# Edge features loaded four quads ahead in a graph attention layer

**Profiler page.** How to read it: one execution, slowest core, us unless ns; L and a number is a source line. 1 busy time by engine, 2 the same in 40 slices (tenths; PEclk the granted TensorE clock), 3 DMA queues, 4 the chain that set the end, 5 groups by cost and what they waited for, 6 DMA issues and landing times.

```text
span 752.3 us, 20326 instructions
## 1 busy us (share of the span) xinstructions
PE 616.5 (82%) x5192; PEld 557.4 (74%) x5192; DVE 552.6 (73%) x2680; ACT 481.2 (64%) x1396; POOL 491.9 (65%) x481
## 2 busy tenths in 40 slices
PE   4156799988898899899989998898999899996830
PEld 2055698878888789788878887887988788885730
DVE  4423599999777688788868878787687688889740
ACT  0012328777777578777858777776778587785661
POOL 1777777777777777777777777777767767600001
PEclk9557999999999899999989999999999999998655
DMA  0467535565565565566655565565556556532110
GB/s 15 57 126 120 117 83 127 137 150 129 131 134 142 115 144 139 130 155 135 152 132 126 134 146 141 133 153 132 126 126 155 131 123 143 135 96 50 39 48 22
DMA packets 201340, 88.92 MB, mean 118 GB/s; under 512 B 80867, under 2 KB 193847, under 8 KB 201240
## 3 DMA queue, kind: packets, MB, share of 16 engines
q1 hardware_dynamic: 186200, 72.57, 39.2%
q0 software_dynamic: 15040, 15.40, 11.9%
HBM read 62.01 MB, written 25.92 MB: 117 GB/s over the span
## 4 chain that ended last, share of the span: by engine, by line
PE 75%; issue 8%; DVE 6%; ACT 3%; POOL 3%; DMA 3%; SPq 0%; ACTq 0%; POOLq 0%; DVEq 0%
PE bank L800 15%; PE bank L804 13%; PE bank L749 13%; PE bank L754 11%; PE bank L787 8%; PE bank L791 6%; PE bank L797 5%; POOL v_sb L578 2%; ACT out_sb L675 2%; DMA v_sb<-in_x,src_now 2%; PE bank L765 1%; DVE stats L1235 1%; PE bank L729 1%; DMA win_src_i<-in_src,start_i 1%; PE bank L779 1%
## 5 line engine op out<-in xcount | busy, mean ns | idle before, releaser
L578 POOL DMA_INDIRECT v_sb<-in_x,src_now x448 | 469.2, 1047 | 143.6 <-issue 134.1
L675 ACT ACTIVATE out_sb<-r_sb,shift,rstd 112x64 f32<-112x64 f32 x896 | 308.0, 429 | 7.1 <-DVE shift L1187 7.1
L804 PE MATMUL bank<-y,hot 128*112 128x128 f32 x896 | 180.4, 285 | 12.2 <-DVE y L1201 12.0
L800 PE MATMUL bank<-node_w,xt_sb 128*112 128x128 f32 x896 | 189.5, 295 | 0.0
L654 ACT COPY vt_sb<-bank 96x512 f32<-96x512 f32 x112 | 65.1, 581 | 171.4 <-PE bank L791 171.4
L800 PEld LDWEIGHTS bank<-node_w,xt_sb 128*112 128x112 f32 x896 | 133.7, 185 | 26.7 <-issue 26.7
L1235 DVE BATCH_NORM_STATS2 stats<-r_sb 112x6 f32<-112x64 f32 x896 | 147.0, 206 | 1.1
L804 PEld LDWEIGHTS bank<-y,hot 128*112 128x112 f32 x896 | 135.8, 187 | 13.6 <-DVE y L1201 13.5
L749 PE MATMUL bank<-edge_w,vt_sb 96*128 96x128 f32 x896 | 124.6, 284 | 9.9 <-ACT xt_sb L656 9.9
L749 PEld LDWEIGHTS bank<-edge_w,vt_sb 96*128 96x128 f32 x896 | 114.2, 200 | 12.4 <-ACT xt_sb L656 12.4
L1218 DVE SCALAR_TENSOR_TENSOR r_sb<-bank,x_sb 112x512 f32<-112x512 f32 x112 | 76.8, 686 | 62.1 <-ACT out_sb L675 48.0
(11 more groups left out here) (237 smaller groups left out, 575.1 us busy)
## 6 DMA issues: line engine op xcount, KB each, us to landing
x_sb<-in_x SPq DMA_DIRECT2D x111, 224.0 KB, 3.1
out<-out_sb SPq DMA_DIRECT2D x111, 224.0 KB
pair_b<-pair_scratch SPq DMA_DIRECT2D x112, 112.0 KB, 2.9
v_sb<-in_x,src_now POOLq DMA_INDIRECT x448
v_sb<-in_edge_attr SPq DMA_DIRECT2D x448, 16.0 KB
first_row<-first_scratch SPq DMA_DIRECT2D x1, 240.0 KB, 3.6
margin_row<-margin_scratch SPq DMA_DIRECT2D x1, 240.0 KB, 5.7
dst_rows_i<-in_dst SPq DMA_DIRECT2D x1, 195.3 KB
```

The lines of the kernel that those rows point to most:

```text
L578: pool.indirect_dma_start(out=v_sb[:, j, w, 0:F], out_offset=None, in_=x, in_offset=bass.IndirectOffsetOnAxis(ap=src_now[:, j // 6, 4 * (j ...
L675: last = nc.scalar.activation(out_sb[:, slot, b, :], r_sb[:, (j - 13) % 4, b, :], ACT.Identity, bias=shift[:, (j - 13) % 4, b:b + 1], scal ...
L800: nc.tensor.matmul(h[0:PW, at:at + 2 * F], xt_sb[:, (j - 9) % RING, w, :], node_w[:], start=False, stop=False)
L804: last = nc.tensor.matmul(h[0:PW, at:at + 2 * F], hot[:, (j - 9) % 2, w, :], y2[:, (j - 9) % 2, w, :, :].rearrange("p j f -> p (j f)"), st ...
```

**Old kernel.**

| | us |
|---|---|
| median of 3 runs | 758.61 (751.6 to 765.9) |
| the profiled execution, its own time | 753.88 |
| its span in the profile | 752.3 |
| PE busy | 616.5 (82%) |
| DVE busy | 552.6 (73%) |
| POOL (GpSimd) busy | 491.9 (65%) |
| ACT busy | 481.2 (64%) |

**Task.**

```python
def _L0_gnn_ref(nfeats, efeats, src, dst, proj_w, attn_w, attn_b, apply_w, apply_b):
    h_src = nfeats[src]
    h_dst = nfeats[dst]
    e = h_src @ attn_w[0, :IN_DIM] + h_dst @ attn_w[0, IN_DIM:] + attn_b[0]
    e = jnp.where(e >= 0, e, NEG_SLOPE * e)
    m = h_src @ proj_w[:, :IN_DIM].T + efeats @ proj_w[:, IN_DIM:].T
    e_max = jax.ops.segment_max(e, dst, num_segments=n_nodes)
    e_exp = jnp.exp(e - e_max[dst])
    denom = jax.ops.segment_sum(e_exp, dst, num_segments=n_nodes)
    alpha = e_exp / denom[dst]
    z = jax.ops.segment_sum(alpha[:, None] * m, dst, num_segments=n_nodes)
    out = jnp.concatenate([nfeats, z], axis=1) @ apply_w.T + apply_b
    return jax.nn.relu(out)
x = _layernorm(x + _L0_gnn_ref(...), axis=-1)
```

**Patch.** The edge features of quad q+4 are issued at step q, behind the other loads of the step; those of quads 0 to 3 are issued ahead of the first step. The function `load` no longer issues them. The wait for the ring slot goes with them.

```diff
+            def features(q, j):
+
+                if not is_quad(q):
+                    return
+                ge(sp, s_tr, q - RING + 1)
+                _, edges = nc.values_load_multi_w_load_instructions(
+                    start_row[0:1, bass.ds(q * 4, 4)], engines=[mybir.EngineType.SP], min_val=0, max_val=N_EDGES - P,
+                    skip_runtime_bounds_check_because="the row is clamped to N_EDGES - P where it is made")
+                for w in range(4):
+                    sp.dma_start(v_sb[:, j, w, F:FV], ef[bass.ds(edges[w], P), :]).then_inc(s_ef[j], 16)
+
             def load(q, j):
...
-                _, edges = nc.values_load_multi_w_load_instructions(
-                    start_row[0:1, bass.ds(q * 4, 4)], engines=[mybir.EngineType.SP], min_val=0, max_val=N_EDGES - P,
-                    skip_runtime_bounds_check_because="the row is clamped to N_EDGES - P where it is made")
-                for w in range(4):
-                    sp.dma_start(v_sb[:, j, w, F:FV], ef[bass.ds(edges[w], P), :]).then_inc(s_ef[j], 16)
                 ge(sp, s_hot_t, q - 3)
...
                 load(q + 1, (j + 1) % RING)
+                features(q + 4, (j + 4) % RING)
                 m = q - 13
...
             load(0, 0)
+            for q in range(4):
+                features(q, q)
             quads(sp, step, NQ - 1 + 13)
```

**Effect.** New time over old: 0.960, so faster.

| | before, us | after, us |
|---|---|---|
| median of the runs (10 each) | 758.68 (751.6 to 765.9) | 729.79 (723.01 to 735.51) |
| the profiled execution, its own time | 753.88 | 727.14 |
| its span | 752.3 | 725.5 |
| PE busy | 616.5 | 606.1 |
| POOL busy | 491.9 | 501.2 |

The ratio of after to before is 0.960, with a 95% interval of 0.956 to 0.965. The kernel is about 4% faster. The ratio is taken from runs within 1.5% of their kernel's fastest, since some executions of a kernel are slower as a whole.

The account below looks back on a forecast made before the run. GpSimd's gathers, landed at about 646 us, were taken to bound PE's last transposes (670.5 us before), the drain unchanged: 758.6 - 24 = 735 us. The forecast was 736 us, between 724 and 754 us.

Parts of the forecast that it names:

- the nameless waits: Before the edge transposes (line 787), 150 to 650 us: 51 PE waits called "issue", 41.3 us, read as waits for edge features.
- The cap: PE's last transposes, at 670.5 us before, can't finish until GpSimd's last gather lands, about 646 us: gain at most 24 us.
- x in time: x, issued at 400.66 us and landing 3.1 us later at 403.8 us, is there before PE is free.
- The late start: At the start, three more quads of feature issues delay the second quad's x some 10 us; PE makes it up.

**Why the prediction was right.**

The main cause: in the kernel before, the four loads of a quad's edge features stood behind the store and x on SyncE's queue and were made only one quad ahead, so they landed after TensorE was free. TensorE idled 41.3 us for them between 150 and 650 us. With the features loaded four quads ahead but kept in their old place in the queue, the kernel took 731.0 us against 752.1 us; with their place changed but not their lead, it took 758.2 us at best and 773.8 us at the median. The lead is what gained. Ahead of these loads stood the store, for which SyncE waited on ScalarE's normalisation, 63.9 us in all from 150 to 650 us in the kernel before:

```profile
SPq L539 <- ACT out_sb L675: 63.9, 51, 3.6
```

No run took this wait away, so how much of the lateness it makes isn't shown.

Whom the nameless waits were for. The prediction read the waits marked "issue" as waits for features, from one place where the transposes started 1.75 us behind the last feature issue. That held. With half of the gathers left out of the kernel before, GpSimd stood still for 246 us, far ahead, and TensorE still idled 51.5 us ahead of the edge transposes (57.6 us with all gathers). In the changed kernel, where only the lead and the place of the features differ, no such wait is left beyond the first, of 9.1 us. The Trainium skill, page "DMA: Bandwidth & Descriptors", section "Anatomy of one DMA", gives a fixed cost of about 2.0 us for a DMA issued from GpSimd and says that most of it is the wait for the write's receipt. The features go by SyncE, and here they were used 1.75 and 1.86 us behind the end of their issue, which is of that size.

The cap. The prediction took only 24 of the 41 us, because GpSimd's stream of 448 gathers, 1.36 us each, ended at 640.6 us whatever TensorE did, and put TensorE's last transposes at 646 us. They started at 645.6 us, and the last gather at 642.7 us. TensorE now waits 19.9 us for gathers between 150 and 640 us. That this is the limit was shown by taking half of the gathers out of the changed kernel: 703.2 us in place of 729.8 us, the last transposes at 621.6 us, no wait for a gather left. With the same gathers left out of the kernel before, they start at 663.4 us. So where the gathers don't hold the kernel the earlier features are worth 41.8 us at the last transposes, about the 41.3 us of waits (one trace each, of kernels whose runs spread by 18 and 9 us); with all gathers, 24.9 us. This was the step that made the size right: by the waits alone one would have forecast 717 us.

That the stream of gathers ended within 2.1 us of where it did before is in part luck. The prediction took it as fixed. In the traces the gathers took 7.1 us more in all (476.3 against 469.2 us), while GpSimd's waits for ScalarE ahead of them went from 7.1 us to 0.3 us.

x in time. The prediction said that x, still one quad ahead, would not take the features' place. From 150 us on the changed kernel has 0.3 us of waits for x. Over the whole run there are 6.4 us in three waits, the longest 4.1 us, at the start.

The late start. Three more quads of feature issues ahead of the first step were expected to delay the second quad. They did: the second quad's x was issued at 50.9 us in place of 42.1 us (some 10 us were forecast), and by 60 us TensorE had made 11 edge transposes in place of 14. By 150 us both kernels had made 80, and GpSimd's stream started as before, at 31 us. So it cost nothing.

The sum. 758.6 - 24 = 735 us was forecast, 736 us with the start and the rest; 729.8 us was measured. The span shrank by 26.8 us: 24.9 us up to the last transposes and 1.9 us behind them. The medians differ by 28.9 us. Of the 5 us more than the 24 us forecast, 0.9 us lie up to the last transposes, 1.9 us in the drain behind them, which the prediction took as unchanged, and 2.1 us between the traces and the medians. On another chip the changed kernel took 735.0 us, but the kernel before took 751.3 us there, so that the gain was 2.3% and not 4%. In the changed kernel's trace from there the last transposes again start at 645.8 us; the drain behind them takes 88.9 us in place of 79.9 us, at a granted clock of 0.62 in place of 0.74. The forecast 646 us held on both chips; why the kernel before was 7 us faster there stays open.

**What to carry to other kernels.**

A queue that issues in order adds up the loads in front of the one that is waited for. Here the last loads of the step, made one step ahead, were what the busiest engine idled for, though each is only 16 KB. Give such loads one more step of lead (here two quads did all that four did) and leave the rest alone. Before counting the idle time as gain, look at the other streams that feed the same consumer, and at when each ends if nothing holds it: the gain stops there.

**What the runs showed of the hardware.**

A gather on GpSimd took 0.944 us at the median of the kernel after, but 1.063 us on average, and the longest 2.7 us. Most of the long ones stand beside one operation of VectorE, line 1210. In the timeline of the kernel after:

```profile
408.68 0.94 POOL L587 DMA_INDIRECT v_sb<-in_x,src_now  x1 [0.30 <-issue]
...
409.16 0.60 DVE L1201 TENSOR_TENSOR hot<-order,pair_col 128x448 f32<-128x448 f32 x1
...
409.92 1.58 POOL L587 DMA_INDIRECT v_sb<-in_x,src_now  x1 [0.30 <-issue]
409.99 0.67 DVE L1210 TENSOR_TENSOR y<-y_sb,alpha 128x512 f32<-128x512 f32 x1
...
411.81 0.95 POOL L587 DMA_INDIRECT v_sb<-in_x,src_now  x1 [0.31 <-issue]
```

The gather beside line 1210 took 1.58 us, the one beside line 1201 took 0.94 us, though both operations read two tensors in SBUF. The whole trace bears this out. From 60 us on, 125 gathers overlap line 1210 within their first 0.944 us; they took 1.32 us on average, and 64 of them took over 1.2 us. The other 301 took 0.96 us on average, 7 of them over 1.2 us; and the 61 among these that overlap line 1201 took 0.97 us. The excess over the median is 0.119 us a gather, 53 us over 448, on the engine that now sets the pace; 47 us of it fall on those 125.

The Trainium skill, page "SBUF — State Buffer", section "SBUF: two separate sides", says that VectorE and GpSimd share a pair of ports that one of them locks for a whole instruction, while the other is blocked; for an operation of VectorE with two inputs in SBUF it says so only against a GpSimd operation that reads SBUF. The gathers beside line 1210 fit that; those beside line 1201, which has two such inputs too, show no such delay. No run here left line 1210 out, so that it is the cause isn't shown. It is also not a matter of how many gathers there are: with half of them left out, one took 1.093 us on average.

The granted clock moved with the waits: from 150 to 600 us it was 0.97 of full speed (2.4 GHz) before and 1.00 after. A matmul of the output product (line 804, now 813) took 285 ns on average before and 279 ns after. It isn't what gained: the kernel with the lead alone had as much PE busy time as before (617.1 and 616.5 us) and was as fast as the change.
